# Front of a Mamba block and order of expert loads: more idle products, a re-laid input projection, earlier silus, another order of loads and splits

**Profiler page.** The page is one execution under the profiler, slowest core; times in us unless marked ns, Lnnn a source line. Parts: engine busy times, 40 slices in busy tenths (PEclk is TensorE's granted clock), DMA queues, the critical chain, the costliest instruction groups (busy, mean ns, idle before and its releaser), DMA issues.

```text
span 693.6 us, 13009 instructions
## 1 busy us (share of the span) xinstructions
PE 640.0 (92%) x3888; PEld 555.5 (80%) x3889; DVE 420.0 (61%) x844; ACT 327.4 (47%) x691; POOL 225.7 (33%) x243
## 2 busy tenths in 40 slices
PE   7879989988999869999989999989999999999992
PEld 6658877777877757788867888789999999999992
DVE  5886888887887747777656766454434343343430
ACT  4754673692595325226533654353444344434431
POOL 2034145235415420027730010134244352525431
PEclk9979999999999978999999999999999999999997
DMA  7030000000000005000899970422734546553321
GB/s 238 1 114 1 9 9 17 8 9 8 15 0 16 17 23 230 1 1 2 315 367 338 416 233 31 137 62 40 250 58 100 205 86 229 157 158 55 45 26 22
DMA packets 23103, 70.17 MB, mean 101 GB/s; under 512 B 4032, under 2 KB 15296, under 8 KB 21280
## 3 DMA queue, kind: packets, MB, share of 16 engines
q1 hardware_dynamic: 14560, 59.53, 22.9%
q0 software_dynamic: 8512, 10.26, 9.2%
HBM read 44.54 MB, written 25.24 MB: 101 GB/s over the span
## 4 chain that ended last, share of the span: by engine, by line
PE 73%; DVE 10%; ACT 6%; DMA 6%; issue 3%; DVEq 0%; POOL 0%; POOLq 0%; ACTq 0%; SPq 0%
PE bank L1299 18%; PE bank L1301 17%; PE bank L1300 17%; PE bank L1417 3%; PE bank L1633 3%; PE bank L1408 2%; DMA whole<-experts_dram 2%; PE bank L1392 2%; DMA split_d<-ring 2%; DVE gate L1049 2%; DVE hl L1051 2%; PE bank L1400 2%; ACT hh L703 2%; ACT xc L561 1%; PE bank L1359 1%
## 5 line engine op out<-in xcount | busy, mean ns | idle before, releaser
L506 POOL DMA_INDIRECT out_dram<-ry,slot_rows x39 | 61.8, 1584 | 111.9 <-ACT ry L766 78.1
L1299 PE MATMUL bank<-ring,xsh 128*128 x234 | 86.5, 370 | 1.9 <-DVE xsl L1244 1.8
L1301 PE MATMUL bank<-ring,xsl 128*128 x234 | 83.0, 355 | 0.0
L1300 PE MATMUL bank<-ring,xsh 128*128 x234 | 82.9, 354 | 0.0
L496 POOL DMA_INDIRECT pair<-xn_d,slot_token x39 | 38.2, 980 | 119.7 <-PE bank L1607 66.2
L750 ACT ACTIVATE rg<-bank 128x256 f32<-128x256 f32 (+1 forms) x117 | 40.7, 349 | 76.5 <-PE bank L1301 75.5
L1258 DVE TENSOR_TENSOR rh<-rg,bank 128x256 f32<-128x256 f32 (+1 forms) x117 | 43.9, 377 | 52.7 <-ACT rg L750 52.6
L1299 PE MATMUL bank<-x2h,ring 128*128 (+1 forms) x160 | 64.2, 402 | 1.9 <-DVE ring L1185 1.7
L1248 DVE TENSOR_TENSOR rhl<-bank,rhh 128x512 fp32r<-128x512 f32 x39 | 27.0, 692 | 64.1 <-ACT rhh L755 64.1
L1300 PE MATMUL bank<-x2l,ring 128*128 (+1 forms) x160 | 63.6, 398 | 0.0
L1301 PE MATMUL bank<-x2h,ring 128*128 (+1 forms) x160 | 63.4, 396 | 0.0
(11 more groups left out here) (254 smaller groups left out, 1709.7 us busy)
## 6 DMA issues: line engine op xcount, KB each, us to landing
whole<-experts_dram SPq DMA_DIRECT2D x9, 1920.0 KB, 10.1
split_d<-ring SPq DMA_DIRECT2D x16, 960.0 KB, 12.1
ring<-split_d SPq DMA_DIRECT2D x4, 3840.0 KB, 12.5
xn_d<-xn SPq DMA_DIRECT2D x16, 128.0 KB, 1.7
out_dram<-res SPq DMA_DIRECT2D x4, 512.0 KB, 9.8
ahead_of<-experts_dram SPq DMA_DIRECT2D x1, 1920.0 KB, 7.5
res<-u_dram SPq DMA_DIRECT2D x1, 1536.0 KB, 9.8
w_in_s<-w_in_dram SPq DMA_DIRECT2D x1, 776.0 KB, 7.2
```

Of the source, the lines that this page charges most:

```text
L506: pool.indirect_dma_start(out_d, bass.IndirectOffsetOnAxis(ap=slot_rows[:, n:n + 1], axis=0), ry[:, n % 2, :], None, bounds_check=(TILES + ...
L1299: pe.matmul(out, ah, bh, start=start, stop=False)
L1300: pe.matmul(out, ah, bl, start=False, stop=False)
L1301: return pe.matmul(out, al, bh, start=False, stop=stop)
```

**Timings so far.**

| what | before |
|---|---|
| time, median of 3 | 695.9 us (695.19 to 698.82) |
| profiled execution, its own time | 695.29 us |
| its span | 693.6 us |
| PE busy | 640.0 us (92%) |
| DVE, ACT busy | 420.0 us, 327.4 us |
| chain that ended last | PE 73%, DVE 10%, ACT 6%, DMA 6%, issue 3% |
| PE busy in 0 to 41 us | 31.4 us |
| PE busy in 349 to 390 us | 36.2 of 41 us |
| PE busy in 390 to 440 us | 50.0 of 50 us |
| a load of one expert (1920 KB), median to landing | 10.1 us |

**Computes.**

```python
zxbcdt = layernorm(x) @ W_in.T                       # 256 -> 1288
z, xBC, dt_raw = split(zxbcdt, [512, 1280])
xBC = silu(conv_b + sum(xpad[:, w:w + L] * conv_w[:, w] for w in range(4)))
...                                                  # chunked scan over 512 tokens, gives y
x = x + (norm(y * silu(z)) * norm_w) @ W_out.T
h = layernorm(x)                                     # 2048 tokens x 256
scores = sigmoid(h @ w_router.T)                     # 8 experts, the best 2 kept, normalised
x = x + sum(comb[e] * expert_e(h) for e in range(8)) + shared_0(h) + shared_1(h)
# expert(h) = (silu(h @ wg.T) * (h @ wu.T)) @ wd.T   # 256 -> 640 -> 256
```

**Change tried.**

- `IDLE`: 20 idle products instead of 6 between the transposes of batch 0 and its first projection.
- The input projection lies in DRAM and on chip as two contiguous parts (the features and the time step; then z), and the load of the z part is issued after two small loads.
- Batch 0: the six silus of the convolution, made in one run behind the z slices and the sums, are made in pairs: two after the second z slice, two after the fourth, two where all six were.
- The second shared expert is staged in the buffer of the first, so the first two routed experts can both be loaded at once; the second one's split waits for the end of the shared experts' split.
- The fourth and fifth experts change order and places (`ORDER`, `PAIR`), the saves follow (`STORED`), one part is split a group of tokens earlier, and the parts of the last two experts are spread wider.

```diff
-IDLE = (16, 6)
+IDLE = (16, 20)
...
-        stage = [ahead_of[0], whole[0]]
+        stage = [ahead_of[0], ahead_of[0]]
...
-        ORDER = (4, 5, 6, 7, 1, 0, 2, 3)
-        PAIR = (2, 0, 2, 0, 1, 2, 0, 3)
-        STORED = 4
-        SPLITS = (((0,), (), (1,), ()), ((2, 3), (4,), (5, 6), (7,)), ((8, 9), (10,), (11, 12), (13,)),
-                  ((14, 15), (16,), (17, 18), (19,)), ((20, 21), (22,), (23, 24), (25,)), ((26,), (27,), (), ()))
+        ORDER = (4, 5, 6, 1, 7, 0, 2, 3)
+        PAIR = (2, 0, 2, 1, 0, 2, 0, 3)
+        STORED = (0, 1, 2, 4)
+        SPLITS = (((1,), (), (2,), ()), ((3, 4), (5,), (6,), (7,)), ((8, 9), (10,), (11, 12), (13,)),
+                  ((14, 15), (16,), (17, 18), (19,)), ((20,), (21,), (22,), (23,)), ((24,), (25,), (26,), (27,)))
...
-            sp_.dma_start(w_in_s[:, :, DI:], w_in_d[:, :, DI:]).then_inc(w_in_loaded, 16)
-            sp_.dma_start(w_in_s[:, :, 0:DI], w_in_d[:, :, 0:DI]).then_inc(w_z_loaded, 16)
+            sp_.dma_start(w_in_s[:, 0:REST], w_in_d[:, 0:REST]).then_inc(w_in_loaded, 16)
             sp_.dma_start(conv_s[:], conv_d).then_inc(small_loaded, 16)
             sp_.dma_start(head_s[:], head_d).then_inc(small_loaded, 16)
+            sp_.dma_start(w_in_s[:, REST:], w_in_d[:, REST:]).then_inc(w_z_loaded, 16)
...
+            load_whole(0)
+            load_whole(1)
+            sp_.wait_ge(wl_ready, PIECES)
             sp_.dma_start(stage[1][:], experts_d[NE + 1]).then_inc(stage_loaded[1], 16)
-            load_whole(0)
             sp_.wait_ge(numbers_ready, 6)
             sp_.dma_start(slot_tag.rearrange("(p s) o -> p s o", p=P), tags[:]).then_inc(rows_filled, 16)
-            sp_.wait_ge(wl_ready, NSH * PIECES)
-            load_whole(1)
             save(0, 0, 4)
-            save(1, 0, 2)
             saved(0)
             load_whole(2)
-            save(1, 2, 4)
+            save(1, 0, 4)
+            sp_.wait_ge(down_step, CH * IT)
+            load_whole(3)
             saved(1)
-            load_whole(3)
-            sp_.wait_ge(down_step, CH * IT)
             load_whole(4)
...
             save(2, 0, 4)
-            save(3, 0, 2)
             saved(2)
             load_whole(5)
-            save(3, 2, 4)
-            saved(3)
+            save(4, 0, 4)
+            saved(4)
             load_whole(6)
...
             front_log(0)
-            for z in range(CH):
-                front_z(0, z)
+            front_z(0, 0)
+            front_z(0, 1)
+            front_silu(0, 0, 2)
+            front_z(0, 2)
+            front_z(0, 3)
+            front_silu(0, 2, 4)
             front_cs_high(0)
             front_sums(0)
-            front_silu(0)
+            front_silu(0, 4, CF)
             decays(0, 0, 0)
...
                 raw, high, _ = part(j, i)
+                if j == 1:
+                    act.wait_ge(wl_ready, NSH * PIECES)
                 act.wait_ge(whole_loaded[PAIR[j]], 16 * PAIR[:j + 1].count(PAIR[j]))
...
-            shared_and_split(0, 1)
+            shared_and_split(0, 1, ((), (), (), (0,)))
...
             gated(0, 1, 4)
+            part_low_of(0, 0)
             name_places()
```

More of the change, by code:

```diff
@@ L22 @@
 DIN = 2 * DI + 2 * NS + HEADS
+REST = KT * (DIN - DI)
 NE, NSH, INTER = 8, 2, 640
@@ L82, in mb @@
             return mamba.enter_context(nc.sbuf_tensor(name, shape, dt))
-        w_in_s = mb("w_in_s", [P, KT, DIN])
+        w_in_s = mb("w_in_s", [P, KT * DIN])
+        w_rest, w_z = w_in_s[:, 0:REST].rearrange("p (k n) -> p k n", k=KT), w_in_s[:, REST:].rearrange("p (k n) -> p k n", k=KT)
         w_out_s = mb("w_out_s", [P, XT, DM])
@@ L340, in saved @@
                 for i in range(4):
-                    sp_.wait_ge(part_saved[PAIR[j] // 2][i], 16 * (j // 2 + 1))
+                    sp_.wait_ge(part_saved[PAIR[j] // 2][i], 16 * sum(PAIR[x] == PAIR[j] for x in STORED if x <= j))
+            load_whole(0)
+            load_whole(1)
+            sp_.wait_ge(wl_ready, PIECES)
             sp_.dma_start(stage[1][:], experts_d[NE + 1]).then_inc(stage_loaded[1], 16)
-            load_whole(0)
             sp_.wait_ge(numbers_ready, 6)
             sp_.dma_start(slot_tag.rearrange("(p s) o -> p s o", p=P), tags[:]).then_inc(rows_filled, 16)
-            sp_.wait_ge(wl_ready, NSH * PIECES)
-            load_whole(1)
             save(0, 0, 4)
-            save(1, 0, 2)
             saved(0)
             load_whole(2)
-            save(1, 2, 4)
+            save(1, 0, 4)
+            sp_.wait_ge(down_step, CH * IT)
+            load_whole(3)
             saved(1)
-            load_whole(3)
-            sp_.wait_ge(down_step, CH * IT)
             load_whole(4)
@@ L524, in _ @@
             act.wait_ge(w_in_loaded, 16)
-            act.activation(winh[:, :, DI:], w_in_s[:, :, DI:], ACT.Copy).then_inc(win_split, 1)
-            act.activation(w_dt[:, :, 0:HEADS], w_in_s[:, :, DIN - HEADS:], ACT.Copy).then_inc(win_split, 1)
+            act.activation(winh[:, :, DI:], w_rest, ACT.Copy).then_inc(win_split, 1)
+            act.activation(w_dt[:, :, 0:HEADS], w_rest[:, :, DIN - DI - HEADS:], ACT.Copy).then_inc(win_split, 1)
             def front_turned(b):
@@ L555, in front_z, with front_silu @@
                 act.activation(zs[:, c, :], rot(Z0 + c)[:], ACT.Silu).then_inc(zs_ready, 1)
-            def front_silu(b):
-                for m in range(CF):
+            def front_silu(b, first=0, end=CF):
+                for m in range(first, end):
                     act.wait_ge(conv_step, 18 * b + 6 * (m // 2) + 5 + m % 2)
@@ L666, in _ @@
             act.wait_ge(w_z_loaded, 16)
-            act.activation(winh[:, :, 0:DI], w_in_s[:, :, 0:DI], ACT.Copy).then_inc(wz_split, 1)
+            act.activation(winh[:, :, 0:DI], w_z, ACT.Copy).then_inc(wz_split, 1)
             act.wait_ge(small_loaded, 64)
@@ L1002, in _ @@
             dve.wait_ge(win_split, 2)
-            dve.tensor_tensor(winl[:, :, DI:], w_in_s[:, :, DI:], winh[:, :, DI:].bitcast(F32), ALU.subtract).then_inc(win_split, 1)
-            dve.tensor_tensor(w_dt[:, :, HEADS:], w_in_s[:, :, DIN - HEADS:], winh[:, :, DIN - HEADS:].bitcast(F32), ALU.subtract).then_inc(win_split, 1)
+            dve.tensor_tensor(winl[:, :, DI:], w_rest, winh[:, :, DI:].bitcast(F32), ALU.subtract).then_inc(win_split, 1)
+            dve.tensor_tensor(w_dt[:, :, HEADS:], w_rest[:, :, DIN - DI - HEADS:], winh[:, :, DIN - HEADS:].bitcast(F32), ALU.subtract).then_inc(win_split, 1)
             front_low(0)
             dve.wait_ge(wz_split, 1)
-            dve.tensor_tensor(winl[:, :, 0:DI], w_in_s[:, :, 0:DI], winh[:, :, 0:DI].bitcast(F32), ALU.subtract).then_inc(wz_split, 1)
+            dve.tensor_tensor(winl[:, :, 0:DI], w_z, winh[:, :, 0:DI].bitcast(F32), ALU.subtract).then_inc(wz_split, 1)
             dve.wait_ge(small_loaded, 64)
@@ L1686 @@
     w_in = rows(np.asarray(L0_attn_W_in).T, KT)
+    w_in = np.concatenate([w_in[:, :, DI:].reshape(P, -1), w_in[:, :, 0:DI].reshape(P, -1)], 1)
     conv = np.concatenate([rows(L0_attn_conv_w, CF).reshape(P, -1), np.asarray(L0_attn_conv_b).reshape(CF, P).T], 1)
```

**Forecast.** TensorE was taken as the limit in the shared-expert stretch, except from 349 to 390 us, where ScalarE waits for loads. Loads gain 5.8 us, the split costs 0.5, the prologue gains 1: 6.3 us, so 689.5 us, range 686.5 to 692.5.

**Effect.** The edit hardly moved the run time (-0.43%).

The changed kernel took 692.5 us (median of 20; 688.7 to 695.9) against 695.8 us for the kernel before (20 executions taken beside it, 692.2 to 698.9). The ratio is 0.9957, 95% interval 0.9940 to 0.9974: 3.0 us faster, between 1.8 and 4.2, where 6.3 us were forecast (the two medians alone are 3.3 us apart).

A forecast was written before the change was run, and what follows sets the result against it.

The forecast's parts named there:

- one small term: Routing stretch, VectorE nearly full: one more split part, about 1.1 us of VectorE, charged as a 0.5 us loss.
- just such a fall (1.7 us) behind the late load: Shared-expert stretch, after TensorE's first gap: products at 0.63 us apiece at a lower clock, estimated to cost 1.7 us.
- Both load waits: Between 349 and 390 us: ScalarE's 3.08 and 3.94 us behind two experts not landed; earlier loads gain 5.8 us.
- the fourth expert's load would need 7.5 us from its issue: Shared-expert stretch: load issued near 354 us instead of 365, 7.5 us to use, there before ScalarE asks.
- The prologue was to bring 1 us: Prologue: full-speed products and four silus moved, against later projection and sums; 1 us gained.
- 1.2 forecast: Prologue: 14 more idle products last 3.5 us in a 2.18 us gap, so projection starts about 1.2 us later.
- 1.05 forecast: Prologue, ScalarE: two silus now stand before the sums, which the segments wait for, delaying them by 1.05 us.
- the case that the forecast set aside: Prologue: weights come much sooner, the exception to the projection starting about 1.2 us later.
- The rival that was named: Load waits move to later experts; projection (1.2 us), sums (1.05), split (1.1) land on the path: 699.2 us; no own chance.

**Why the prediction was wrong.**

The direction was right, and the loads gave most of what they were to give; the gain was 3.0 us by the ratio instead of 6.3, above all because one small term was several times too small.

**The main cause: one part of the weight split, put among the routing steps.** The prediction saw that the change moves one part of the first expert (1.1 us of VectorE) to where VectorE is nearly full, and charged 0.5 us. It cost about 2.7 us: moved up alone in the kernel before, it made the 40 hidden slices take 174.63 us instead of 172.03 and the time 0.4% longer (ratio 1.0039, 1.0015 to 1.0062); put back in the changed kernel, it made them take 166.69 instead of 169.42, and the time came to 0.9908 of before (0.9881 to 0.9936; median 690.9 us against 696.2). Those slices are then 5.3 us shorter than before, nearly the 5.8 us that the loads were to bring.

The cost has two halves. About 1.1 us is the part itself: TensorE already waited 0.87 us there for VectorE to empty its four banks, so there was no slack and each microsecond went through (the wait became 1.94). The other 1.6 us came from the clock: the granted clock fell to 0.50 of full, the same products took 0.63 us instead of 0.39, and the step from slice 11 to 12 took 6.26 us instead of 4.65. In three profiles with the part the wait there was 1.94 to 2.00 us and the clock fell behind it; in three without it the wait was 0.85 to 0.87 us and it did not. These six are single executions. Over 12 executions the part moved up alone cost 0.39%, which fits the fall, but the interval (0.15 to 0.62%) begins where the delay alone would stand (1.1 us, 0.16%), so that the clock falls there every time is not shown. The Trainium skill, "TensorE: Matmul & The Clock Gate", section "Part 1: The HAM clock gate", says that the array has two rates, 1.2 and 2.4 GHz, and that idling throttles it; these traces agree, with 0.50 and 1.00 granted. Not every wait of this length brought a fall, though: with the part moved up alone, the clock stayed at 1.00 behind a later wait of 2.00 us. The prediction had priced just such a fall (1.7 us) behind the late load, where it was to vanish, and did not ask whether the part that it charged 0.5 us would bring one back. With 2.7 us in place of 0.5, and the loads at what they gave (5.4 us, below), the forecast's own sum is 3.7 us, within the measured range.

**Both load waits were to vanish (5.8 us).** The stretch around them became 4.8 us shorter, and with 0.6 us from the rest of the slices 5.4 us, so this term was nearly right in size. That is in part luck: 0.5 us of it lie earlier, where a third load wait (2.33 us, for the second expert) that the prediction did not count is gone too. The step that failed in this term is that the fourth expert's load would need 7.5 us from its issue. It needed 13.2, and ScalarE still waited 1.82 us of the former 3.94. With the second expert's copy cut to an eighth the same load took 7.3 us and the wait was gone: the copies ahead of it had filled the engines, and none of its packets moved for nearly 6 us after its issue. The Trainium skill, "DMA: Bandwidth & Descriptors", section "Issuing engines are not separate DMA queues", says that DMAs started by ScalarE, SyncE or GpSimd run on the same 16 engines and interleave. The trace agrees on the shared engines, with a DMA share of 1.02 and 409 GB/s as the load was issued; it shows no interleaving here, where SyncE started both on one queue and the copies' packets went first.

**The prologue was to bring 1 us.** At its own end it did: the first decays started at 38.18 us instead of 39.12 (38.05 to 38.30 in three more profiles with the new prologue, 41.41 in one more with the old). The steps came out smaller than forecast but to the same sum: the projection started 0.75 us later (1.2 forecast), the sums 0.36 us later (1.05 forecast). The weights did come much sooner (2.1 us), the case that the forecast set aside; the projection's last operand was then complete at 11.85 us, and it was the added idle products that held the projection until 14.13. Whether 1 us reaches the end is not shown: the changed prologue alone gave 0.9988, with an interval from 0.9964 to 1.0013 that holds both 1 us and nothing, and the start of the shared experts varied by 3 us between two kernels with the same old prologue.

**The rival that was named** (the waits merely move, and the added work lands on the path, 699.2 us) was half right: the added part did land on the path in full, but most of the wait was gone for good.

**What to carry to other kernels.**

Before work is moved into a stretch, look at who waits there already: where the limiting engine waits for the very engine that gets the work, even 0.87 us, the work costs its full length. Then ask what the longer gap does to TensorE's clock; here that cost more (1.6 us) than the work itself (1.1 us). And a load's time to landing depends on what was issued ahead of it and is still moving: the same load took 7.3 us or 13.2, with 3.4 MB less or more of copies (seven eighths of four times 960 KB) before it on the same queue.

**What the runs showed of the hardware.**

A wait of TensorE near 2 us at the routing's end (1.94, 1.99 and 2.00 us in three kernels) was each time followed by a fall of the granted clock to 0.50, in the changed kernel 0.9 us after the products had begun again, so that the slow products stand behind the gap and not in it. Elsewhere a wait of 2.00 us was followed by none (ahead of 381.31 us, with the split part moved up alone), so the length of the wait does not decide it alone. A load of 15 KB packets that SyncE issued behind copies on the same queue moved no packet for nearly 6 us, until the copies were almost out. And the Mamba block, the same instructions from the prologue to its end, took 227.9 to 231.7 us in six profiles (from the first decays to slice 0), the longest with a granted clock of 0.87 in its last 52 us, where the others had 0.91 to 0.93.
